# Distances stored segment by segment, low halves in four PSUM banks, path products padded to 128 partitions

### Which function is being tuned?

```python
D = sqrt(max(aa + bb - 2*a@b.T, 0))          # a = ctx[b] (77 rows), b = layernorm(x)[b] (256 rows)
R[i, j] = D[i, j] + min(R[i-1, j], R[i, j-1], R[i-1, j-1])
path = backtrack(R)                          # from the last cell to the first
expanded[j] = sum of ctx[i] over the cells (i, j) of the path
x = x + expanded
xt = layernorm(x); e = argmax(softmax(xt @ Wr + br)); gate = max(softmax(...))
x = x + gate * (relu(ln(xt) @ W1[e] + b1[e]) @ W2[e] + b2[e])
```

### What was edited?

The DRAM table of distances becomes (pair, segment, row, 65): each row of a segment has a word of 1e30 ahead of its 64 distances. Each load then fills whole partitions with one run of 77 x 65 words, and VectorE waits once for all 16 loads. The low halves use banks 3 to 6. The path, context rows, `half`, `middle` and the context's logits have 128 partitions, with zeroed context rows from 77 on.

```diff
-    dist_dram = nc.dram_tensor("dist_rows", (B, T, S), F32).ap()
+    dist_dram = nc.dram_tensor("dist_rows", (B, SEG, T, SW + 1), F32).ap()
-        dist = area(4, S, parts=T)
+        dist = area(4, SEG, SW + 1, parts=T)
-        ec = Area(b2_all)(2, GB, D, parts=T)
+        ec = Area(b2_all)(2, GB, D)
-        path = area(3, GB * S, parts=T)
+        path = area(3, GB * S)
+        LOW = bank[3:3 + CHUNKS]
...
-                sp.dma_start(dist_dram[b:b + 1, :, :].rearrange("b t j -> t (b j)"), dist[:, q, :])
+                sp.dma_start(dist_dram[b:b + 1, :, :, :].rearrange("b k t j -> t (b k) j"), dist[:, q, :, :])
...
-                    sp.dma_start(cost[32 * QUAD[k] + first:32 * QUAD[k] + last, 1 + LAG * k:1 + LAG * k + T, 1:SW + 1],
-                                 dist_dram[first:last, :, k * SW:(k + 1) * SW]).then_inc(sig[f"cost_loaded{k}"], 16)
+                    sp.dma_start(cost[32 * QUAD[k] + first:32 * QUAD[k] + last, 1 + LAG * k:1 + LAG * k + T, :].rearrange("p t j -> p (t j)"),
+                                 dist_dram[first:last, k:k + 1, :, :].rearrange("b k t j -> b (k t j)")).then_inc(sig["cost_loaded"], 16)
...
             def load_ec(g):
                 if g == 0:
-                    sp.wait_ge(sig["path_done"], 1)
+                    sp.wait_ge(sig["ec_cleared"], 1)
             def load_rows(g):
+                if g == 0:
+                    sp.wait_ge(sig["path_done"], 1)
...
+            gp.memset(c_logits[:, :, :], 0.0).then_inc(sig["a_cleared"], 1)
+            gp.memset(dist, BIG).then_inc(sig["a_cleared"], 1)
...
             move_column(gp, NCH - 1, 3, "gp_moved")
+            gp.memset(ec, 0.0).then_inc(sig["ec_cleared"], 1)
...
-                    sc.activation(mem_h[...], bank[5 + m % 2][:, :], ACT.Copy)\
+                    sc.activation(mem_h[...], LOW[j][:, :], ACT.Copy)\
...
-                    last = sc.activation(path[:, g % 3, q * S:(q + 1) * S], phi[0:T, :], ACT.Abs, bias=middle[...])
+                    last = sc.activation(path[:, g % 3, q * S:(q + 1) * S], phi[:, :], ACT.Abs, bias=middle[...])
...
+            dve.wait_ge(sig["cost_loaded"], 16 * SEG * len(GROUPS))
+            ve.memset(half[64:P, :], -1.0).then_inc(sig["padded"], 1)
+            ve.memset(middle[64:P, :], 0.0).then_inc(sig["padded"], 1)
...
-                if s % LAG == 0 and s // LAG < SEG:
-                    dve.wait_ge(sig[f"cost_loaded{s // LAG}"], 16 * len(GROUPS))
...
-                after(pe, sig["lo_kept"], m - 1)
-                te.matmul(bank[5 + m % 2][:, :], diag[:, n % 2, :], mem_f[...], start=True, stop=False)
-                te.matmul(bank[5 + m % 2][:, :], minus_h[:, :], mem_h[...], start=False, stop=True)\
+                after(pe, sig["lo_kept"], m - CHUNKS + 1)
+                te.matmul(LOW[j][:, :], diag[:, n % 2, :], mem_f[...], start=True, stop=False)
+                te.matmul(LOW[j][:, :], minus_h[:, :], mem_h[...], start=False, stop=True)\
```

More of the change, by code:

```diff
@@ L166, in build @@
         bounds_t = sb("bounds_t", [T, 2, B])
-        middle = sb("middle", [T, B])
-        half = sb("half", [T, B])
+        middle = sb("middle", [P, B])
+        half = sb("half", [P, B])
         x_logits = sb("x_logits", [P, NTOK // P, E])
         spread = sb("spread", [P, NTOK // P])
-        c_logits = sb("c_logits", [T, B, E])
+        c_logits = sb("c_logits", [P, B, E])
         b2_all = sb("b2_all", [P, E * D])
@@ L319, in store_dist @@
                 sp.wait_ge(sig["dist_ready"], b + 1)
-                sp.dma_start(dist_dram[b:b + 1, :, :].rearrange("b t j -> t (b j)"), dist[:, q, :]).then_inc(sig[f"dist_stored{q}"], 16)
+                sp.dma_start(dist_dram[b:b + 1, :, :, :].rearrange("b k t j -> t (b k) j"), dist[:, q, :, :]).then_inc(sig[f"dist_stored{q}"], 16)
                 for first, last in GROUPS:
@@ L371, in load_ec @@
                 if g == 0:
-                    sp.wait_ge(sig["path_done"], 1)
+                    sp.wait_ge(sig["ec_cleared"], 1)
                 if g >= 2:
                     sp.wait_ge(sig["moved_done"], (g - 1) * GB)
-                sp.dma_start(ec[:, g % 2, :, :], ctx[g * GB:(g + 1) * GB, :, :].rearrange("b t d -> t b d")).then_inc(sig[f"ec_loaded{g % 2}"], 16)
+                sp.dma_start(ec[0:T, g % 2, :, :], ctx[g * GB:(g + 1) * GB, :, :].rearrange("b t d -> t b d")).then_inc(sig[f"ec_loaded{g % 2}"], 16)
             def load_rows(g):
                 r = g % SETS
+                if g == 0:
+                    sp.wait_ge(sig["path_done"], 1)
                 if g == SETS - 1:
@@ L452, in _ @@
             gp.memset(norms, 0.0).then_inc(sig["a_cleared"], 1)
+            gp.memset(c_logits[:, :, :], 0.0).then_inc(sig["a_cleared"], 1)
+            gp.memset(dist, BIG).then_inc(sig["a_cleared"], 1)
             gp.memset(cost, BIG).then_inc(sig["cost_filled"], 1)
             pool.wait_ge(sig["const_made"], N_CONST)
-            pool.wait_ge(sig["a_cleared"], 2)
+            pool.wait_ge(sig["a_cleared"], 4)
             pool.wait_ge(sig["cost_filled"], 1)
@@ L478, in finish_dist @@
                 pool.wait_ge(sig["corr_ready"], b + 1)
-                gp.tensor_tensor(dist[:, r, :], corr[:, r, :], root[:, r, :], ALU.add).then_inc(sig["dist_ready"], 1)
+                gp.tensor_tensor(dist[:, r, :, 1:SW + 1], corr[:, r, :].rearrange("p (k j) -> p k j", k=SEG),
+                                 root[:, r, :].rearrange("p (k j) -> p k j", k=SEG), ALU.add).then_inc(sig["dist_ready"], 1)
             pipeline(pool, B - LATE, AR, [(0, residue), (0, finish_dist)], peel=B // AR)
@@ L559, in sum_norms @@
                 sc.activation(norms[0:T, u, :], bank[6 + u][0:T, 0:S], ACT.Identity, bias=cc[:, q, :]).then_inc(sig["norms_ready"], 1)
-                sc.activation(c_logits[:, bass.ds(b, 1), :].rearrange("p b e -> p (b e)"), bank[6 + u][0:T, S:S + E], ACT.Copy)\
+                sc.activation(c_logits[0:T, bass.ds(b, 1), :].rearrange("p b e -> p (b e)"), bank[6 + u][0:T, S:S + E], ACT.Copy)\
                     .then_inc(sig["c_logits_kept"], 1)
@@ L579, in square_root @@
                 sc.activation(root2[:, r, :], root[:, r, :], ACT.Square).then_inc(sig["root2_ready"], 1)
-            act.wait_ge(sig["a_cleared"], 2)
+            act.wait_ge(sig["a_cleared"], 4)
             pipeline(act, B, AR, [(1, deviations), (4, sum_norms), (6, take_root), (6, keep_logits), (2, squares), (6, square_root), (2, read_turned), (0, load_w1)], peel=B // AR)
@@ L606, in low @@
                     act.wait_ge(sig["lo_made"], m + 1)
-                    sc.activation(mem_h[:, to + WSLOT + j * 512:to + WSLOT + (j + 1) * 512], bank[5 + m % 2][:, :], ACT.Copy)\
+                    sc.activation(mem_h[:, to + WSLOT + j * 512:to + WSLOT + (j + 1) * 512], LOW[j][:, :], ACT.Copy)\
                         .then_inc(sig["lo_kept"], 1)
@@ L613, in distances @@
                 for q in range(GB):
-                    last = sc.activation(path[:, g % 3, q * S:(q + 1) * S], phi[0:T, :], ACT.Abs, bias=middle[:, g * GB + q:g * GB + q + 1])
+                    last = sc.activation(path[:, g % 3, q * S:(q + 1) * S], phi[:, :], ACT.Abs, bias=middle[:, g * GB + q:g * GB + q + 1])
                 last.then_inc(sig["apart_ready"], 1)
@@ L646, in _ @@
                 weight_squares(E - EARLY + n, "w2", e, w2_mem[:, EARLY * WSLOT:(EARLY + 1) * WSLOT])
-            weight_norms(2, E, E + EARLY, bank[3][:, 0:EARLY])
+            weight_norms(2, E, E + EARLY, bank[1][:, 0:EARLY])
             for n in range(5):
@@ L812, in _ @@
                 dve.wait_ge(sig[f"dist_stored{r}"], 16 * (b // 4))
-                ve.tensor_tensor(dist[:, r, :], corr[:, r, :], root[:, r, :], ALU.add).then_inc(sig["dist_ready"], 1)
+                ve.tensor_tensor(dist[:, r, :, 1:SW + 1], corr[:, r, :].rearrange("p (k j) -> p k j", k=SEG),
+                                 root[:, r, :].rearrange("p (k j) -> p k j", k=SEG), ALU.add).then_inc(sig["dist_ready"], 1)
             dve.wait_ge(sig["tables_made"], 1)
+            dve.wait_ge(sig["cost_loaded"], 16 * SEG * len(GROUPS))
             inside_rows = inside.rearrange("p (r j) -> p r j", j=S)
             ve.memset(inside, 1.0).then_inc(sig["pattern_made"], 1)
+            ve.memset(half[64:P, :], -1.0).then_inc(sig["padded"], 1)
+            ve.memset(middle[64:P, :], 0.0).then_inc(sig["padded"], 1)
             ve.memset(entry[0:32, 0, 0:(OFF + 1) * S], 0.0).then_inc(sig["pattern_made"], 1)
@@ L933, in _ @@
             link(ve.tensor_scalar(bounds_t[:, :, :].rearrange("p u b -> p (u b)"), bank[7][0:T, 0:2 * B], -0.5, None, ALU.mult))
-            link(ve.scalar_tensor_tensor(out=half[:, :], in0=bounds_t[:, 0, :], scalar=0.125, in1=bounds_t[:, 1, :], op0=ALU.add, op1=ALU.subtract))
-            ve.tensor_tensor(middle[:, :], bounds_t[:, 0, :], bounds_t[:, 1, :], ALU.add).then_inc(sig["path_read"], 1)
+            dve.wait_ge(sig["padded"], 2)
```

(12 more changed lines are left out.)

### What does the profiler show before the change?

One profiled execution on the slowest core, in us unless ns is written; L12 is line 12 of the kernel. 1 busy time (PEld: TensorE's weight loads), 2 busy tenths in 40 slices (PEclk: granted clock), 3 DMA queues, 4 the chain that ended last, 5 costly groups with the idle time before them and its releaser, 6 DMA issues.

```text
span 934.2 us, 18694 instructions
## 1 busy us (share of the span) xinstructions
PE 698.1 (75%) x5073; PEld 569.5 (61%) x5074; DVE 634.2 (68%) x1967; ACT 447.3 (48%) x1057; POOL 279.5 (30%) x431
## 2 busy tenths in 40 slices
PE   1777643003667645999509999999999999999994
PEld 0656532001222222888408888889888888988883
DVE  3899756179967236699816777676777767677762
ACT  1898749216555555243305444444444444444440
POOL 4266623046621000067740122111112221111121
PEclk9999977555898977555558999999999999999997
DMA  4566974480113002456661111111111111111100
GB/s 117 155 200 199 156 149 48 47 253 15 18 17 97 1 0 82 152 164 218 202 204 32 41 36 53 52 45 56 45 41 35 51 51 45 56 50 47 36 12 1
DMA packets 76451, 76.51 MB, mean 82 GB/s; under 512 B 25722, under 2 KB 70111, under 8 KB 76256
## 3 DMA queue, kind: packets, MB, share of 16 engines
q1 hardware_dynamic: 67264, 50.31, 22.1%
q0 software_dynamic: 6944, 17.01, 5.2%
q10 hardware_dynamic: 2176, 8.39, 2.7%
HBM read 52.60 MB, written 23.66 MB: 82 GB/s over the span
## 4 chain that ended last, share of the span: by engine, by line
PE 66%; DVE 8%; ACT 8%; issue 5%; DMA 5%; SPq 4%; POOL 2%; POOLq 0%; DVEq 0%; ACTq 0%
PE bank L1201 8%; PE bank L1281 7%; PE bank L1282 7%; PE bank L1283 7%; PE bank L1298 7%; PE bank L1299 7%; PE bank L1300 7%; PE bank L1227 6%; ACT w_mem L599 3%; PE bank L1232 3%; SPq L332 2%; DMA w_mem<-in_x 2%; PE bank L1265 2%; SPq L291 2%; PE bank L1202 2%
## 5 line engine op out<-in xcount | busy, mean ns | idle before, releaser
L700 ACT ACTIVATE work<-bank,b_s,relu_scale 128x256 f32<-128x256 f32 x312 | 159.0, 559 | 203.4 <-PE bank L1283 200.5
L513 POOL DMA_INDIRECT out<-work x78 | 86.1, 1104 | 357.4 <-DVE work L1123 328.2
L1281 PE MATMUL bank<-work,w_mem 128*128 128x256 f16 x624 | 171.5, 275 | 1.0 <-DVE work L1096 1.0
L1282 PE MATMUL bank<-work,w_mem 128*128 128x256 f16 x624 | 171.5, 275 | 0.0
L1283 PE MATMUL bank<-work,w_mem 128*128 128x256 f16 x624 | 171.4, 275 | 0.0
L1298 PE MATMUL bank<-w_mem 128*128 x624 | 170.1, 273 | 0.0
L1299 PE MATMUL bank<-w_mem 128*128 x624 | 170.1, 273 | 0.0
L1300 PE MATMUL bank<-w_mem 128*128 x624 | 170.1, 273 | 0.0
L1106 DVE CAST w_mem<-work 128x512 f16<-128x512 f32 x156 | 66.3, 425 | 118.1 <-ACT work L700 116.6
L1201 PE MATMUL bank<-w_mem,diag 128*128 128x512 f32 x128 | 81.5, 723 | 47.1 <-ACT w_mem L607 38.4
L1108 DVE TENSOR_TENSOR w_mem<-work,w_mem 128x512 f16<-128x512 f32 x156 | 108.0, 692 | 5.4
(11 more groups left out here) (213 smaller groups left out, 1322.9 us busy)
## 6 DMA issues: line engine op xcount, KB each, us to landing
work<-sorted_rows SPq DMA_DIRECT2D x39, 260.0 KB, 2.8
w_mem<-in_x SPq DMA_DIRECT2D x32, 256.0 KB, 3.3
w_mem<-in_L_ffn_W ACTq DMA_DIRECT2D x8, 1024.0 KB, 5.8
w_mem<-in_L_ffn_W SPq DMA_DIRECT2D x8, 1024.0 KB, 10.6
work<-in_x SPq DMA_DIRECT2D x6, 1024.0 KB, 7.4
w_mem<-in_ctx SPq DMA_DIRECT2D x32, 77.0 KB
dist_rows<-w_mem SPq DMA_DIRECT2D x32, 77.0 KB
b_all<-in_ctx SPq DMA_DIRECT2D x8, 308.0 KB
```

The lines of the kernel that those rows point to most:

```text
L513: gp.indirect_dma_start(out_rows, bass.IndirectOffsetOnAxis(ap=tile_in[:, q, t, C_ID:C_ID + 1].bitcast(I32), axis=0), y_o[:, q % OUTS, t, ...
L700: last = sc.activation(h_f[:, j, (c % 2) * TR:(c % 2 + 1) * TR], bank[1 + j][:, (c % 2) * TR:(c % 2 + 1) * TR], ACT.Relu, bias=b1_s[:, bas ...
L1281: te.matmul(to, hi, x_hi[:, u, d, :], start=(d == 0), stop=False)
L1282: te.matmul(to, hi, x_lo[:, u, d, :], start=False, stop=False)
```

### How fast was the old version?

| | us |
|---|---|
| time, median of 3 (lowest to highest) | 929.94 (929.63 to 931.25) |
| the profiled execution: its time; its span | 936.02; 934.2 |
| busy in the span: PE, DVE, ACT, POOL | 698.1, 634.2, 447.3, 279.5 |
| four pairs in the distance stage, 57.8 to 90.2 us | 10.8 |
| the same, 100.7 to 126.6 and 126.6 to 139.4 us | 25.9 and 12.8 |
| last instruction of ScalarE for distances ends | 152.7 |
| first scan of the cost table; last one of the four that waited for loads | 180.0; 191.7 |
| w2 loads issued; ScalarE's first square of w2 | 179.9 to 199.4; 207.4 |
| VectorE reaches the scales (walk row 36); passes them | 309.9; 340.7 |
| path done; first path product | 365.6; 369.9 |
| first scatter; last scatter ends | 398.2; 482.0 |
| first tile of the expert stage loaded from | 485.2 |

### Faster or slower?

Faster: a run takes 4.5% less time than it did.

| | median us (lowest to highest) | ratio to before, 95% interval |
|---|---|---|
| before, beside these runs | 929.79 (927.25 to 931.25) | |
| changed | 888.16 (884.21 to 890.87) | 0.9552 (0.951 to 0.9594) |

What follows compares the result with a forecast made beforehand. Two chains, VectorE's table and walk and ScalarE/TensorE's weight splitting, meet at the path walk's end (about 365 us); the later one sets everything after. 929.9 - 13 - 20 - 31 - 6 = about 860 us, range 845 to 884.

Steps and rivals of the forecast that it cites:

- The main cause: Weight splitting: with four banks ScalarE stays ahead and VectorE's 30.8 us wait for weight norms at row 36 goes; 31 us.
- The forecast 4.8 us a set: Weight splitting: with four banks ScalarE's own work, about 4.8 us a set, should set the pace; a set took 8.2.
- The step that failed: Distance stage and table start: long-run segment loads give back 13 us, and an earlier table another 20 us.
- The first half: Distance stage: segment loads' issues hold SyncE's queue; long runs return about 17 us, less about 4 for stores in more pieces.
- The second half: After the last distances: about 20 us back from load waits and late last stores; table begins near 150 us, not 188.
- The padding: Path products: padded, TensorE probably gets the full clock, but 64 scatters at 1.27 us limit the gain to about 6 us.
- the feared way to a slower kernel: Distance stage: 9,856 store pieces of 260 B saturate the DMA engines, +85 us, giving 945 us; chance of slower 0.03.
- The 4 us that the forecast took off: Distance stage: about 4 us lost because stores consist of four times as many pieces, taken off the 17 us.

### Why was the prediction right in direction and too low in time?

The measured 888.16 us lie above the range of 845 to 884 us that was given around 860; the gain is 42 us where 70 were forecast. Before, two chains met at the end of the path walk: VectorE (cost table, then the walk) and ScalarE with TensorE (high and low halves of the weights).

**The main cause was named and sized rightly.** The gain comes above all from the four PSUM banks. With two, ScalarE and TensorE waited for each other and a set of weights took 8.1 us; with four it takes 5.4. So the weight norms are there when VectorE reaches row 36 of its walk, and its wait of 30.8 us (forecast: 31) goes. With the four banks alone put into the kernel before, that wait was gone and the kernel took 903.36 us against 932.56, a ratio of 0.9698 (0.9666 to 0.9729). The new layout of the distances alone gained 4.8 us by the medians, the padding alone 9.6. The forecast 4.8 us a set was a little short; it did not matter, as the norms were there before VectorE asked for them.

**The step that failed: that long runs would give the distance stage 13 us and the start of the cost table another 20.** Together they gave 4.1 us (2.6 and 1.5), which is nearly the whole miss.

The first half read the stop of the distance stage as SyncE's queue being held by issues of up to 3.75 us. The four issues of the first group did fall from 8.8 to 2.23 us, but the x load behind them still took 13.8 us to land (11.1 before): 1.3 MB of distances were on the DMA engines ahead of it. Most of the cost sat in the transfer, and the chain of waits had shown it: the longest piece there was the landing of the x load, not the issue. Part of the term was also miscounted: the 25.9 us set against 10.8 were four pairs against three, so what the loads cost there was 13.5 us (25.9 and 12.8, less seven pairs of 3.6), not 17. With all segment loads issued once, behind the last store, the last distances were made 12.8 us earlier than before the change, near the 13 forecast.

The second half took the time between the last distances and the first scan as nearly free: 161.9 to 187.9 us before, about 149 to 155 in the forecast's sum ("near 150" in its words, which does not fit the sum), 159.3 to 183.8 after. A store and then the loads still have to land there, one behind the other: 24.5 us with four groups, 19.6 with one. With one group the table started 15.0 us earlier than in the change, 19 of the 33 forecast us, and the kernel took 873.27 us, a ratio of 0.9382 against 0.9552 for the change. The rest of the 33 us no run gave back.

**Why the last loads are slow.** The last group is four loads of four partitions. Each is now four runs of 20 KB, and they took 11.3 us for 0.3 MB; with four times the bytes in 16 runs a load, 11.3 us too. With no weights loaded behind them they took 8.2. While they ran alone, the busy share of the 16 DMA engines was 0.24, as of four engines, at 44 GB/s; with 16 runs a load it was 1.08 at 137 GB/s. So a transfer of few long runs leaves most engines out: 16 runs on four engines and 64 runs on 16 are four each. The Trainium skill, "DMA: Bandwidth & Descriptors", section "Why a DMA increments its semaphore by 16 and not by 1", says that a DMA goes to the largest number of engines up to 16 that divides its slowest dimension, so 4 for 4 partitions; the busy share of 0.24 agrees with it. That count is not all: 32 runs a load are eight for each engine and took 13.4 us, not twice 11.3, at 217 GB/s; why a run was quicker there stays open. The single wait for all loads also stands ahead of VectorE's memsets now, so that 2.5 us of them come after the load (181.3 to 183.8 us) where they were hidden in the wait before.

**The padding was right, its size a little low** (8.9 us, forecast 6). Over the 40 us from 370 to 410 of the kernel before, TensorE was busy all the time at a granted clock of 0.50, its lower level, on operands of 77 partitions; with 128 the clock was 0.83 at first and 0.70 after. With the padding alone the stage took 110.6 us instead of 119.6, and the clock was 0.84 in its first 20 us, where a kernel with the four banks and 77 partitions had 0.50. What ended the gain was as forecast: the first scatter starts 27.1 us after the path instead of 32.6, and from there GpSimd issues its 64 scatters at 1.28 us each, without a pause, to the last at 437.3 us. The Trainium skill, "TensorE: Matmul & The Clock Gate", section "What's actually happening", says that the gate goes by how busy TensorE has been. Taken as time with an instruction in work, that does not hold here: busy for 40.0 of 40 us it stayed at the lower level, and busy for 18.06 of 21 us on 128 partitions it had the higher one for most of the time.

**The stores' 260-byte pieces, the feared way to a slower kernel, did not come true.** They were given twice the 10.8 us period and 85 us in all; as that period is three pairs, twice of it would have been about 115 us. Behind 9,856 pieces instead of 2,464 longer ones, a pair took 3.7 us in the distance stage instead of 3.6. The 4 us that the forecast took off for them fit: GpSimd reached its 21st pair at 114.9 us instead of 110.5, and at 114.3 to 115.9 in all five kernels with this layout against 109.5 to 110.6 in the three without. Some of it is the start, where two new memsets stand (1.2 us of GpSimd's time); what the pieces and what the start cost was not separated.

### What carries over to other kernels?

When two engines pass data through PSUM and each waits for the other, give the exchange as many banks as a unit of work has chunks, and look for the wait on a third engine that this removes. Cheaper DMA issues do not make a transfer cheaper: read what lies behind the issue, in the landing of the loads that follow. A load that is cut in stages to overlap can cost more in what it delays than it hides; here one group of 2.6 MB at the end beat four groups along the way by about 15 us, and a small last group on four partitions did not land sooner than one of four times its bytes on 16.

### What did the runs show of the hardware?

- Four loads of 4 runs of 20 KB landed 11.3 us after the last issue, four loads of 16 such runs 11.3 us, four of 32 runs 13.4 us, all with w2 loads behind them; 0.3, 1.3 and 2.6 MB. The busy share of the 16 DMA engines was 0.24 in the first (w2 held back), 1.08 in the second, 1.00 in the third.
- A store of 308 pieces of 260 B landed in 2.0 us with free queues and in 8.8 us with a group of segment loads issued just ahead of it.
- TensorE stayed at a granted clock of 0.50 through 40 us without a gap on 77 partitions; with the same products padded to 128 it had 0.83 in the first 21 us.
